# Decoder layer with attention, a state-space block and experts: outputs of TensorE in two rings of banks, one step list for each engine

## The diff under test

Nearly every function is rewritten. The parts that matter, cut to their core:

- Banks: three for scores and the experts' up products, three for all other steps, one for the heads' sums, one for the shared experts. A step takes the next bank of its ring in the order of TensorE's own list, and waits until the fill three places earlier is freed.
- Order: each engine has a list of its own, written out.
- Attention: four heads per values step, each head in 32 rows of `bank_o`; one copy to `oT`; a transpose takes the place of the product by `pair_sum`. `probs` has four buffers in place of two, and the square root's Newton steps are three in place of four.
- Convolution: three transforms of length 128 with 512 columns, products by lags on VectorE (`lags`), three transforms back.
- Experts: three batches in the first group (31 blocks) and one in the second (15); the bias of the second layer is part of the addition on VectorE; block results are stored in order, and the tokens' rows are fetched by an indirect DMA and weighted at the end.

```diff
-        ring_s = [ctx.enter_context(nc.psum_tensor(f"ring_s{i}", [P, 512], F32)) for i in range(2)]
-        ring_u = [ctx.enter_context(nc.psum_tensor(f"ring_u{i}", [P, 512], F32)) for i in range(2)]
+        ring_s = [ctx.enter_context(nc.psum_tensor(f"ring_s{i}", [P, 512], F32)) for i in range(NS_RING)]
+        ring_g = [ctx.enter_context(nc.psum_tensor(f"ring_g{i}", [P, 512], F32)) for i in range(NG_RING)]
         bank_o = ctx.enter_context(nc.psum_tensor("bank_o", [P, 512], F32))
-        bank_m = ctx.enter_context(nc.psum_tensor("bank_m", [P, 512], F32))
-        bank_d = ctx.enter_context(nc.psum_tensor("bank_d", [P, 512], F32))
-        bank_r = ctx.enter_context(nc.psum_tensor("bank_r", [P, 512], F32))
+        bank_a = ctx.enter_context(nc.psum_tensor("bank_a", [P, 512], F32))
...
+PE_ORDER = """
+xT:0 qkv:0.0 qkv:0.1 vectors xT:1 fold1 fold2b fold2a qT:0.0 fold3 qT:0.1 qT:0.2 qT:0.3 qkv:1.0 qkv:1.1 qT:0.4 qT:0.5
...
+            def take(name, *at):
+                k = g_at(name, *at)
+                if k >= NG_RING:
+                    pe.wait_ge(g_free[k % NG_RING], k // NG_RING)
+                return ring_g[k % NG_RING]
...
-                    last = mm(bank_m[:, c:c + 64], oT[:, p % 2, P * j:P * (j + 1)], pair_sum[:, :],
-                              start=True, stop=True)
+            def rows_step(quad):
+                bank = take("rows", quad)
+                pe.wait_ge(oT_ready, quad + 1)
+                for j in range(NT):
+                    last = tp(bank[:, P * j:P * (j + 1)], oT[:, quad % 2, P * j:P * (j + 1)])
...
-                for j in range(NT):
-                    last = mm(ring_u[f][:, P * c:P * (c + 1)], mat[:, j, P * c:P * (c + 1)], xn[:, j, :],
-                              start=(j == 0), stop=(j == NT - 1))
+                mm(bank[:, :], conv_tab[:, n, :], xn[:, :, :].rearrange("p j d -> p (j d)"),
+                   start=True, stop=True).then_inc(g_full, 1)
...
-                for f in range(NT * half, NT * (half + 1)):
-                    mat = cosm if f < NT else sin_inv
-                    last = mm(bank_d[:, P * j:P * (j + 1)], mat[:, f % NT, P * j:P * (j + 1)], spec[:, f, :],
-                              start=(f == 0), stop=(f == 2 * NT - 1))
+                for n in range(NSTREAM):
+                    pe.wait_ge(spec_ready, NSTREAM * b + n + 1)
+                    last = mm(bank[:, :], conv_tab[:, NSTREAM + n, :], spec[:, n, :, :].rearrange("p j d -> p (j d)"),
+                              start=(n == 0), stop=(n == NSTREAM - 1))
...
+            def lags(b, n):
+                dve.wait_ge(g_full, g_done(f"dft:{b}.{n}", *([f"down:{b - 1}"] if b else [])))
+                x = g_bank("dft", b, n)[:, :].rearrange("p (j d) -> p j d", j=NT)
+                part = (fb, kc, ks)
+                for m in range(1, NT):
+                    op(tt(part[m - 1][:, m:NT, :], x[:, 0:NT - m, :], taps_f[:, n, m:m + 1, :].broadcast_to([P, NT - m, D]), ALU.mult))
+                tt(spec[:, n, :, :], x, taps_f[:, n, 0:1, :].broadcast_to([P, NT, D]), ALU.mult).then_inc(g_freed("dft", b, n)[0], 1)
...
-                    last = mm(dst, ones2[0:1, :], b2_blk[0:1, k % SLOTS, :], start=False, stop=True)
...
+                tt(y_blk[:, k % SLOTS, :], g_bank("bd", k)[:, 0:D], w_blk[:, k % SLOTS, B2_AT:PACK], ALU.add).then_inc(g_freed("bd", k)[0], 1)
```

More of the change, by code:

```diff
@@ L39 @@
 NPAIR = NH // 2
+NPROB = 4
+NQUAD = NPAIR // 2
 PW = 5 * SEQ
@@ L84 @@
[L84 to L97, removed]
@@ L98 @@
-XW = D + 2
-PACK = HID + HC + HID
+GROUP = [0, 0, 0, 1]
+SIZE = [GROUP.count(g) for g in range(2)]
+FROM = [GROUP.index(g) for g in range(2)]
+GROUPS = 2
+NB = [2 * n * SEQ // P + NE - 1 for n in SIZE]
+BLOCK0 = [0, NB[0]]
+NBLOCKS = sum(NB)
+BLOCKS = [(g, q) for g in range(GROUPS) for q in range(NB[g])]
+CAPACITY = [n * SEQ for n in SIZE]
+GROUP_ROWS = [NE * n + (NE - 1) * P for n in CAPACITY]
+ROW0 = [0, GROUP_ROWS[0]]
+ZERO_ROWS = 8
+PACK = HID + HC + HID + D
+B2_AT = HID + HC + HID
 FAR = 65536.0
@@ L102 @@
 SLOTS = 6
[L105 to L139, removed]
@@ L142, in run @@
[L142 to L174, removed]
+NS_RING, NG_RING = 3, 3
@@ L177, in build, with g_at, s_at, play @@
+def g_at(name, *at):
+    return G_AT[word(name, *at)]
+def s_at(name, *at):
+    return S_AT[word(name, *at)]
+def play(order, steps):
+    for w in order.split():
+        name, _, at = w.partition(":")
+        steps[name](*(int(n) for n in at.split(".") if n))
 def build(nc, t, out):
@@ L239, in build @@
         gate4 = sb("gate4", [P, 1])
+        xT = sb("xT", [P, SEQ])
+        oT = sb("oT", [P, 2, SEQ])
+        ry = sb("ry", [P, NT, 4])
+        y_att = sb("y_att", [P, NT, D])
+        yT = sb("yT", [P, SEQ])
+        x1 = sb("x1", [P, B, NT, D])
+        acc = x1
+        x1T = sb("x1T", [P, SEQ])
+        attnT = x1T
+        xn = sb("xn", [P, NT, D])
+        fb = sb("fb", [P, NT, D])
+        stats = sb("stats", [P, NT, 6])
+        mean_var = sb("mean_var", [P, 6, NT, 2])
+        var_eps = sb("var_eps", [P, 6, NT])
+        rstd = sb("rstd", [P, 6, NT])
+        sc = sb("sc", [P, NT * XH, G])
+        sc_max = sb("sc_max", [P, NT * XH])
+        sc_sum = sb("sc_sum", [P, NT * XH])
+        gates = sb("gates", [P, NT, NE])
+        gmax = sb("gmax", [P, NT])
+        cmp_a, cmp_b = (fb[:, 2 * k:2 * k + 2, :].rearrange("p a (j e f) -> p (a j) e f", j=2, e=NE) for k in range(2))
+        chosen_g = sb("chosen_g", [P, NT, NE])
+        w_tok_g = sb("w_tok_g", [P, NT, NE])
+        chosen_bf = sb("chosen_bf", [P, NT, NE], BF16)
+        row = sb("row", [P, NT, NE])
+        from_last, from_first = (sb(n, [P, NT, NE]) for n in ("from_last", "from_first"))
+        last_row, first_of = (sb(n, [P, NT]) for n in ("last_row", "first_of"))
+        blocks_of, start_of, end_of = (sb(n, [P, NE]) for n in ("blocks_of", "start_of", "end_of"))
+        expert_of = sb("expert_of", [P, max(NB)])
+        source_of = sb("source_of", [P, max(NB)])
         scratch = ExitStack()
@@ L628, in first, with taps @@
-            def first(b):
+                for n in range(4):
+                    last = tp(bank[:, n * P:(n + 1) * P], packs[:, n, :])
+                last.then_inc(g_full, 1)
+            def taps(q, h):
+                bank = take("taps", q, h)
+                pe.wait_ge(pro_sb, 4 + q)
+                for d in range(16):
+                    last = mm(bank[0:IM, JM * d:JM * (d + 1)], uf[:, 16 * h + d, :], pv[:, 16 * h + d, :],
+                              start=True, stop=True)
+                last.then_inc(g_full, 1)
@@ new lines, in kernel_dft, with xT_step @@
+            def kernel_dft(f):
+                pe.wait_ge(kconst_ready, 1)
+                mm(take("kernel", f)[:, :], conv_tab[:, 1 + f, :], kld.rearrange("p j d -> p (j d)"),
+                   start=True, stop=True).then_inc(g_full, 1)
+            def xT_step(b):
+                bank = take("xT", b)
+                pe.wait_ge(x_landed[b], 16)
+                if b == 0:
+                    pe.wait_ge(ld_attn, 16 * 6)
+                for j in range(NT):
+                    last = tp(bank[:, P * j:P * (j + 1)], x1[:, b, j, :])
+                last.then_inc(g_full, 1)
@@ L630, in first, with qkv_step, qT_step @@
+            def qkv_step(b, n):
+                bank = take("qkv", b, n)
+                pe.wait_ge(*g_freed("xT", b))
+                for j in range(2):
+                    k = 2 * n + j
+                    last = mm(bank[:, QKV * j:QKV * (j + 1)], xT[:, P * k:P * (k + 1)], wqkv[:, :], start=True, stop=True)
+                last.then_inc(g_full, 1)
+            def qT_step(b, n):
+                bank = take("qT", b, n)[:, :].bitcast(BF16).rearrange("p (a j q) -> p a j q", a=2, j=NT)
                 if b == 0:
@@ L654, in fill @@
                 last.then_inc(s_full, 1)
-            def values(pair):
-                b, p = divmod(pair, NPAIR)
-                pe.wait_ge(masked, pair + 1)
-                if pair >= 1:
-                    pe.wait_ge(oT_ready, pair)
-                if p == 0:
-                    pe.wait_ge(v_ready, b + 1)
-                if p == 1 and b:
-                    pe.wait_ge(x_used, b)
-                for start in (True, False):
-                    for s in range(4):
-                        r, j = s % 2, ((0, 3), (1, 2))[s // 2][0 if start else 1]
-                        c = COL[(r, j)]
-                        last = mm(bank_o[32 * s:32 * s + 32, P * j:SEQ], vv[:, j, p // 2, :],
-                                  probs[:, p % 2, c:c + SEQ - P * j], start=start, stop=not start)
-                last.then_inc(pv_done, 1)
@@ L686, in close, with values @@
-            def close(i, p):
-                pair = i * NPAIR + p - 1
-                if 0 <= pair < B * NPAIR:
-                    values(pair)
-            def tokens(i, p):
-                pair = i * NPAIR + p - 2
-                if 0 <= pair < B * NPAIR:
-                    token_rows(pair)
+            def values(quad):
```

(165 more changed lines are left out.)

1287 lines of the change are left out of this document (582 added, 705 removed).

## The computation

```python
x = layernorm(x + attn(x))       # 16 heads of 8, 4 key/value heads, scores 50*tanh(s/50), causal
x = layernorm(x + xattn(x, ctx)) # below
x = layernorm(x + ffn(x))        # below
# xattn: softmax over 32 context rows in 4 heads -> c_t (mean over the heads, times V)
xn = layernorm(x) * (1 + gate*scale_in) + gate*shift_in       # scales, shifts = c_t @ W_film
K  = 2 * einsum('dn,dnl->dl', dC, exp(dtA * arange(L))).real  # 64 states for each feature
y  = irfft(rfft(xn, 2L) * rfft(K, 2L))[:L] + xn * D_skip      # a causal convolution over the tokens
xt = x + y * (1 + gate*scale_out) + gate*shift_out
xattn = layernorm(xt + gelu(layernorm(xt) @ W1 + b1) @ W2 + b2)
# ffn: the mean of 2 shared experts on all tokens + the best 2 of 8 experts by softmax weight
```

## The kernel as it stood

| | |
|---|---|
| median of 3 runs | 789.08 us (787.2 to 796.27) |
| profiled execution: its time, its span | 789.08 us, 787.0 us |
| TensorE matmul (PE) busy | 574.2 us, 73% of the span |
| TensorE weight load (PEld) busy | 408.6 us, 52% |
| VectorE (DVE), ScalarE (ACT), GpSimd (POOL) busy | 362.5, 338.3, 251.1 us |
| chain that ended last, by engine | PE 46%, DVE 20%, DMA 7%, POOL 7%, issue 7%, ACT 7% |

### Its profile

The page is one execution under the profiler, slowest core; times in us unless marked ns, Lnnn a source line. Parts: engine busy times, 40 slices in busy tenths (PEclk is TensorE's granted clock), DMA queues, the critical chain, the costliest instruction groups (busy, mean ns, idle before and its releaser), DMA issues.

```text
span 787.0 us, 10406 instructions
## 1 busy us (share of the span) xinstructions
PE 574.2 (73%) x3665; PEld 408.6 (52%) x3665; DVE 362.5 (46%) x1067; ACT 338.3 (43%) x565; POOL 251.1 (32%) x296
## 2 busy tenths in 40 slices
PE   2545551788788879888699783996978696978870
PEld 1214331456445643655436761765865674867760
DVE  4878379516483465645524581226422240033113
ACT  1285674565737556555375141330322242322320
POOL 3205037102250354412513137213341427032231
PEclk8755675687679979968589897899977788896985
DMA  4400000496000000000000101632161302656622
GB/s 124 147 1 1 1 1 0 90 161 195 1 1 1 15 1 0 1 1 1 1 0 1 55 8 47 182 102 68 42 199 51 114 21 99 191 164 175 196 85 80
DMA packets 37763, 51.60 MB, mean 66 GB/s; under 512 B 7097, under 2 KB 27362, under 8 KB 37442
## 3 DMA queue, kind: packets, MB, share of 16 engines
q1 hardware_dynamic: 35218, 45.82, 21.1%
q0 software_dynamic: 2496, 5.15, 1.8%
HBM read 41.28 MB, written 13.86 MB: 70 GB/s over the span
## 4 chain that ended last, share of the span: by engine, by line
PE 46%; DVE 20%; DMA 7%; POOL 7%; issue 7%; ACT 7%; SPq 5%; POOLq 0%; DVEq 0%; ACTq 0%
SPq L427 5%; PE bank_d L760 4%; PE ring_s L850 4%; PE ring_s L652 3%; PE ring_u L747 3%; PE bank_o L669 3%; PE bank_o L880 3%; PE bank_m L682 3%; PE bank_o L866 3%; DMA token_pairs<-y_blk,x_blk 3%; PE ring_s L844 2%; PE ring_u L739 2%; POOL expert_rows L1150 2%; PE bank_r L546 2%; DMA x_blk<-expert_rows 2%
## 5 line engine op out<-in xcount | busy, mean ns | idle before, releaser
L958 ACT ACTIVATE probs<-ring_s 128x512 f32<-128x512 f32 (+1 forms) x192 | 95.4, 523 | 118.9 <-PE ring_s L652 117.2
L1100 POOL TENSOR_SCALAR_AFFINE_SELECT probs<-probs 128x256 f32<-128x256 f32 (+1 forms) x96 | 51.7, 570 | 175.8 <-ACT probs L964 175.8
L652 PE MATMUL ring_s<-qT,kT 64*128 64x128 bf16 (+3 forms) x256 | 64.9, 354 | 47.2 <-ACT probs L958 35.9
L1013 ACT ACTIVATE g_ring<-ring_s,w_blk 128x128 f32<-128x128 f32 x184 | 52.5, 369 | 100.4 <-PE ring_s L850 95.3
L1161 POOL DMA_INDIRECT token_pairs<-y_blk,x_blk x46 | 45.6, 991 | 141.4 <-DVE y_blk L1672 140.3
L964 ACT ACTIVATE probs<-probs 128x2560 f32<-128x2560 f32 x32 | 74.7, 2336 | 0.8
L652 PEld LDWEIGHTS ring_s<-qT,kT 64*128 64x128 bf16 x256 | 16.4, 97 | 93.8 <-ACT probs L958 56.9
L682 PE MATMUL bank_m<-pair_sum,oT 128*128 128x64 f32 x256 | 44.5, 330 | 21.8 <-DVE oT L1467 21.8
L850 PE MATMUL ring_s<-xT_blk,w_blk 128*128 128x128 f32 x368 | 57.0, 306 | 4.6 <-DVE xT_blk L1665 2.9
L1063 POOL TENSOR_TENSOR rstd<-var_eps,neg_half 128x4 f32<-128x4 f32 x24 | 24.9, 1036 | 104.4 <-DVE var_eps L1394 104.1
L850 PEld LDWEIGHTS ring_s<-xT_blk,w_blk 128*128 128x128 f32 x368 | 53.2, 221 | 7.2 <-issue 4.7
(11 more groups left out here) (356 smaller groups left out, 1094.5 us busy)
## 6 DMA issues: line engine op xcount, KB each, us to landing
w_blk<-expert_pack SPq DMA_DIRECT2D x46, 514.0 KB
expert_pack<-in_L_ffn_W SPq DMA_DIRECT2D x16, 256.0 KB
expert_rows<-blank SPq DMA_DIRECT2D x2, 1560.0 KB, 12.0
x_blk<-expert_rows SPq DMA_DIRECT2D x46, 65.0 KB, 4.0
y_pair<-token_pairs SPq DMA_DIRECT2D x4, 512.0 KB
x_in<-in_x SPq DMA_DIRECT2D x4, 256.0 KB, 2.8
cosm<-in_c_cos SPq DMA_DIRECT2D x1, 1024.0 KB, 5.8
sin_fwd<-in_c_sin_fwd SPq DMA_DIRECT2D x1, 1024.0 KB, 8.7
```

The source lines that it names most:

```text
L652: last = mm(bank[:, c:c + w], kT[64 * r:64 * r + 64, p // 2, P * j:P * (j + 1)], qT[64 * r:64 * r + 64, p, P * j:SEQ], start=True, stop=True)
L958: f(probs[:, p % 2, BASE[n]:BASE[n] + WIDTH[n]], ring_s[k % 2][:, 0:WIDTH[n]], ACT.Tanh, scale=1.0 / (CAP * float(np.sqrt(np.float32(HD))) ...
L1013: last = f(g_ring[:, s % RING, P * n:P * (n + 1)], ring_s[s % 2][:, P * n:P * (n + 1)], ACT.Gelu, bias=w_blk[:, k % SLOTS, HID + n:HID + n ...
L1100: last = g.affine_select(out=v, in_=v, compare_op=ALU.is_ge, fill=0.0, base=0, pattern=[[0, v.shape[1]], [1, P]], channel_multiplier=-1)
```

## A guess before measuring

The prediction took TensorE to bound most of the kernel, busy for 574.2 of 787.0 us. From 789 us it took 95 us of removed TensorE work and 35 us of idle time, giving 659 us, range 610 to 710.

## Measured

Run time went down by 20.6%.

The kernel after takes 621.84 us (616.17 to 625.12, 12 runs) against 785.83 us (777.40 to 796.27, 12 runs): the ratio is 0.7939, with a 95% interval from 0.7905 to 0.7974, so 164 us are gone. The profiled execution has a span of 622.3 us. The profile of the kernel before is of one of its slower executions (789.08 us at a mean granted clock of 0.798; beside the experiments it ran at 0.803 to 0.843), so a small difference in busy time against it can be that execution's own.

The account below looks back on a forecast made before the run.

Parts of the forecast that it names:

- the removed work: TensorE products taken out of convolution, token rows and expert blocks: together 95 us of TensorE work, priced as gain.
- the convolution's small products: Four groups of the two transforms on TensorE, 78.4 us, replaced by 24 products of 512 columns: a gain of 54 us.
- the token rows: 64 transposes stand for 128 products by the pair sum on TensorE: about half of 44.5 us goes, 22 us.
- the bias: Bias products of the expert blocks on TensorE go: 18.4 us, in the larger of two groups.
- The new transforms: Convolution on TensorE: 24 products with 512 columns, 48 records at 0.49 us each, so 24 us.
- this work counts one for one: All 95 us of removed TensorE work come off the time, most lying where TensorE is the busiest engine.
- 35 us for lists, rings and buffers: Separate lists, deeper rings and four probability buffers give back 35 us of TensorE's 213 us idle time.
- The way to the slower side: Late VectorE releases of the three general banks hold later TensorE steps; idle rises from 213 to some 320 us, time near 800.

## Review

### Why the prediction was right, and which step of it failed

The forecast was 659 us with a range from 610 to 710, faster with a chance of 0.94; 621.84 us lie in the range. The direction held, but that the sum came near is in part luck: it priced the removed work some 38 to 58 us too high and all the rest 72 to 92 us too low.

**The main cause** of the 164 us is the deeper buffering of the attention stage, together with the work taken from TensorE (the convolution's small products, the products by `pair_sum`, the bias products). With two banks for scores in place of three the kernel after took 667.2 us, 45 more, nearly all of it in the attention stage; with three buffers for the probabilities in place of four and VectorE's old copies besides, 680.6. With the removed products alone put back it took 658.8 us, 37 more. With all of this back it took 737.9, and its attention stage 391.0 us against 394.8 before the change. So together they are worth 116 us: the buffers with the copies 59 to 79 (621.8 to 680.6, or 658.8 to 737.9), the work 37 to 57 (621.8 to 658.8, or 680.6 to 737.9). The lists of the kernel after were written for three banks, and no run gave the kernel before a third one; so the 45 us are what the bank is worth in the new order, and what it would bring in the old one is not shown.

- *The work was sized nearly right*: 95 us were forecast for the convolution, the token rows and the bias; the groups lost 78.4 + 44.5 + 24.6 - 35.1 = 112 us. The new transforms were put at 24 us and took 23.2; the token rows gave 33 us where 22 were forecast, and the bias 25 where one of its two groups, 18, was counted.
- *The step that failed is that this work counts one for one*, since "most of it lies in stretches in which TensorE is the busiest engine". It was the busiest, for 293 of 395 us of the attention stage, but that left 101 us of waits, and work put back went in part into waits. Put back, 85 us of it cost 37 us, as TensorE's idle time fell from 182 to 144; taken from the kernel before, 76 us of busy time gave 31. The transforms alone gave 12 us for 37.
- *The second step that failed is its mate: 35 us for lists, rings and buffers.* All that is not removed work came to 107 to 127 us (164 less 57 or 37), and one bank alone was worth 45 us. The fall of TensorE's idle time (213 to 182 us) looks like those 35 us and misleads: with the old work in it, TensorE idles for 144 us in the kernel after.
- *Busy time was taken for a fixed amount.* With all the removed work put back, TensorE was busy for 513.4 us in the kernel after, and for 574.2 in the kernel before, for nearly the same products. The means of the granted clock are 0.864 and 0.798 (0.848 to 0.870 and 0.803 to 0.843 over the executions that were timed side by side), and the convolution's products of 128 columns left records of 275 to 277 ns in the mean in place of 288 to 313. So a wait that was taken away paid twice here: with a third bank the attention stage lost 25.5 us of TensorE's idle time and 17 us of its busy time, for the same instructions. The Trainium skill says of this, in "TensorE: Matmul & The Clock Gate", under "What's actually happening", that "the default state is throttled, and activity releases the throttle"; these runs agree, with 0.74 for that stage at two banks, where TensorE idled for 99 of 334 us, and 0.78 at three, where it idled for 74 of 292. The idle share alone does not settle it: with the old work and the shallower buffers both back it idled for 95 of 391 us, a smaller share than either, and the clock was 0.74.
- *The way to the slower side*, late releases in the general ring that hold all later steps, did not come about: the kernel after has one general ring of three banks where there were five banks shared by hand, and TensorE's waits there for VectorE are 8.2 us at the longest line, which waits for an input (`sc`) and not for a bank. TensorE's idle time fell by 31 us, where this way needed it to rise by 107.
- *The start was not in the sum.* The first tanh begins at 52.4 us in place of 41.1. Zeros for some 9 MB of the experts' rows are issued ahead of the third batch's input, and TensorE's list has that batch's transposes ahead of the first scores. Of the kernel after, by start and length in us on the queue of the loads:

```profile
21.49 14.47 SPq L451 DMA_DIRECT2D expert_rows<-zero_rows  x4
...
36.00 6.04 SPq L451 DMA_DIRECT2D x<-in_x  x2
```

The input is issued at 36.00 us, and TensorE waited 10.7 us for it at one place, one of two such waits that come to 17.7 us. This is read from the trace alone, as no run moved the zeros or the transposes.

**What stays open**: the 56 us of the experts' stage that are left with the removed work, the shallower buffers and the old copies back (351.1 to 295.1 us). By the traces, TensorE's busy time there fell from 263.6 to 239.0 us and its idle time from 87.5 to 56.1. The convolution's share of that stage is 15.2 us in place of 27.1, as a batch more has gone through it earlier, so some 12 us of the 56 are work that moved to the attention stage. The wait at the shared experts' down products, 14.1 us for VectorE in the kernel before, is gone. Which of the lists, the grouping of the batches by three and one, the block results stored in order, or the shared experts' own bank did the rest was not tried, and neither was the general ring of three banks nor the square root's one Newton step fewer.

### What to carry to other kernels

Where four engines hand tiles round and none is busy for the whole of a stage (here TensorE, for 74% of the attention stage), price removed work at a part of its busy time (here, put back into the new order, 12 us for 37 of the transforms, 17 for 25 of the bias, 37 for 85 of all), and look at the depth of the ring between the two engines that wait for each other most; a large sum of short waits on both sides of one ring was its sign here, 36 us on TensorE's and 117 us on ScalarE's. Try the depth by itself: it is one number in the code, and in the new order one bank was worth 45 us, against 37 for all the products that were taken away. Do not add such prices up: work and buffers cost 37 and 59 us apart and 116 together. Do not read the gain of a reordering from the fall of the idle time, as busy time moves with it.

### What the runs showed of the hardware that was not expected

The same product has two prices, by the level of TensorE's clock at which it falls. In the kernel before, the products of the convolution's way back (L760) in two stretches, one right after the other; columns: stretch in us, its length, busy us (x records) of PE and PEld, granted clock, the DMA engines' busy share, GB/s:

```profile
441.50:448.20 6.70, 3.73 (x16) 3.53 (x16) 0.50 0.00 0
448.30:458.40 10.10, 4.14 (x32) 3.81 (x32) 1.00 0.00 0
```

These are the two levels, 1.2 and 2.4 GHz: 3.73/16 = 0.233 us of busy time for a record at the lower and 4.14/32 = 0.129 us at the higher. Most records last 421 ns in the first stretch and 275 in the second; they overlap, so neither is the price, and a group's mean such as 309 or 313 ns mixes the two. In the 6.8 us ahead of the first stretch TensorE was busy for 3.1 us, at full clock; in the first stretch it was busy throughout, at half; then the clock was full again.

Work that was put back changed the price of other work, and not always the same way. With all the removed products back the granted clock of the attention stage rose from 0.78 to 0.84, and TensorE's busy time grew by 73 us for 85 us of products. With the transforms' alone it grew by 24 for 37. With the bias products alone it grew by 31 for 25, as the down products behind them left records of 311 ns in place of 296. The start is no measure of this: the same instructions there ran at 0.70, 0.91 and 0.92 in different kernels.
